# Layer 1 of a recommendation tower: pair factors placed by on-chip transfers instead of selection matmuls

### What is the reference?

```python
e = stack([tbl_f[ids[:, f]] for f in range(39)], axis=1)        # (512, 39, 16)
X0 = Xi = e
for W in (W0, W1):                                              # (39*39, 128), (39*128, 128)
    z = einsum('bmd,bnd->bdmn', X0, Xi)
    Xi = einsum('bdp,po->bod', z.reshape(b, d, -1), W)
    res.append(Xi)
z = sum(concatenate(res, axis=1), axis=-1)                      # (512, 256)
h = maximum(concatenate([z, dense_ctx], axis=1) @ W_top1 + b_top1, 0)
h = maximum(h @ W_top2 + b_top2, 0)
y = h @ W_top3                                                  # all in fp32
```

### What does the change do?

Pairs of fields (m, m + d) are ordered by their distance d. A tile's embeddings are copied by VectorE and ScalarE into `ext`, 123 rows (6 + 3 x 39) that repeat the fields with period 39, and 16 fp32 transposes per tile turn them into `turned`. The right factors of a pair tile are 117 consecutive rows of `turned` from row k, the left factors three blocks of 39 rows from it; transfers from SBUF to SBUF bring them to the partitions on which VectorE multiplies. The selection matmuls and the split into three bf16 parts are gone. The products of a group come as one chunk of 78 rows x 512, multiplied unsplit as full fp32, and three chunks of 117 x 1024, split as before. The first tile goes group by group like the others. W0 is brought into the new order at the start by matmuls with 0/1 matrices that VectorE makes. The embeddings of two tiles instead of four are kept, and a gather waits for the copy of the tile two before it. A tile is extended and transposed at the start of the last group of the tile before.

```diff
-            def select(s):
...
-                nc.tensor.matmul(ps_sel[s % AHEAD][0:rows, :], pick,
-                                 parts_t[p % 2][:, g * GB:(g + 1) * GB, :].rearrange("r b d -> r (b d)"),
-                                 start=True, stop=True).then_inc(s_sel, 1)
...
+STEP = KT
+BACK = STEP - 1
+ROWS0 = 2 * NF
+TURNED = R + BACK
+EARLY = 32
+CHUNKS = 4
+NR = 6
+NH = 3
+NL = 2
+NE = 2
+def tiles_of(i):
+    return (0,) if i == 0 else (2 * i - 1, 2 * i)
+def turns_first(q):
+    return q % GROUPS == GROUPS - 1 and q < GS - 1
...
+            def load_left(q):
+                t, g = divmod(q, GROUPS)
+                if q >= NL:
+                    sp.wait_ge(s_prod, (q - NL + 1) * CHUNKS)
+                for i in range(3):
+                    sp.dma_start(left[q % NL][i * NF:(i + 1) * NF, :],
+                                 turned[t % 2][BACK + STEP * i:BACK + STEP * i + NF, g, :],
+                                 ).then_inc(s_left_in[q % NL], 16)
+            def load_right(c):
+                q, i = divmod(c, CHUNKS)
+                t, g = divmod(q, GROUPS)
+                rc = split_index(c)
+                if rc >= NR:
+                    sp.wait_ge(s_lo, rc - NR + 1)
+                for n, k in enumerate(tiles_of(i)):
+                    sp.dma_start(right[rc % NR][0:R, n, :], turned[t % 2][k:k + R, g, :]).then_inc(s_right_in[rc % NR], 16)
+            for q in range(GS):
+                if q % GROUPS == 0:
+                    sp.wait_ge(s_turned_a, 2 * (q // GROUPS + 1))
+                    sp.wait_ge(s_turned_d, 2 * (q // GROUPS + 1))
+                load_left(q)
+                for i in range(1, CHUNKS):
+                    load_right(q * CHUNKS + i)
...
+            def extend_d(t):
+                if t:
+                    dve.wait_ge(s_turn, 4 * t)
+                for f0, f1, there in ((0, EARLY, s_gather_early[t]), (EARLY, NF, s_gather[t])):
+                    dve.wait_ge(there, 16 * (f1 - f0))
+                    for i in range(3):
+                        last = nc.vector.tensor_copy(ext_fields(f0, f1)[:, i, :, :], emb_fields(t, f0, f1))
+                last.then_inc(s_ext_d, 1)
...
+                nc.vector.tensor_tensor(right[rc % NR][0:R], right[rc % NR][0:R],
+                                        left[q % NL][0:R, :].unsqueeze(1).to_broadcast([R, 2, COLS]),
+                                        ALU.mult).then_inc(s_prod, 1)
...
+            for q in range(GS):
+                for i in range(CHUNKS):
+                    c = q * CHUNKS + i
+                    if i == 0 and turns_first(q):
+                        extend_d(q // GROUPS + 1)
+                        take_turned_d(q // GROUPS + 1)
+                    split_lo(c + 2)
+                    if q > 0 and i < 2:
+                        spread(q - 1, 2 * i)
+                        spread(q - 1, 2 * i + 1)
+                    if i == 2 and mlp_tile(q) is not None:
                         add_ctx(mlp_tile(q))
+                    multiply(c + 3)
...
+            def layer1(c):
+                q, i = divmod(c, CHUNKS)
+                x = x_bank(q)[:, :]
+                if i == 0:
+                    if q >= 2:
+                        pe.wait_ge(s_x1, q - 1)
+                    pe.wait_ge(s_prod, c + 1)
+                    nc.tensor.matmul(x, wr_plain[:, :], prod0[q % 2][:, :], start=True, stop=False).then_inc(s_l1, 1)
                     return
+                rc = split_index(c)
...
+                pe.wait_ge(s_hi, rc + 1)
+                for n, k in enumerate(tiles_of(i)):
+                    nc.tensor.matmul(x, wr[:, k, 1, :], hi[0:R, n, :], start=False, stop=False)
+                    nc.tensor.matmul(x, wr[:, k, 0, :], hi[0:R, n, :], start=False, stop=False)
+                pe.wait_ge(s_lo, rc + 1)
+                for n, k in enumerate(tiles_of(i)):
+                    last = nc.tensor.matmul(x, wr[:, k, 0, :], lo[0:R, n, :], start=False, stop=(k == KT - 1))
+                last.then_inc(s_l1, 1)
...
+            for q in range(GS):
+                if turns_first(q):
+                    turn_tile(q // GROUPS + 1)
+                for i in range(CHUNKS):
+                    c = q * CHUNKS + i
+                    if q > 0 and i == 0:
                         turn_e(q - 1)
+                    layer1(c)
+                    if q > 0:
+                        if i == 1:
                             turn_x1(q - 1)
+                        if i >= 2:
+                            interact(q - 1, 2 * i - 4)
+                            interact(q - 1, 2 * i - 3)
+                    part = layer2_part(c)
                     if part:
                         layer2(*part)
```

More of the change, by code:

```diff
@@ L76, in prep_of @@
[L76 to L109, removed]
@@ L112, in left_from @@
[L112 to L135, removed]
@@ L177, in cin_tower, with turn_entries, field @@
+def mlp_tile(q):
+    return q // GROUPS - 1 if q % GROUPS == GROUPS - 1 and q >= GROUPS else None
+def turn_entries():
+    return [entry for q in range(GS) for entry in [("e", q, 0)] + [("z", q, j) for j in range(SUB)]]
+def field(m):
+    return (m - BACK) % NF
 def cin_tower(nc, A, out):
@@ L184, in sem, with windows @@
             return ctx.enter_context(nc.semaphore(name))
+        def windows(ap, offset, *dims):
+            return bass.AP(ap.tensor, ap.offset + offset, [ap.ap[0]] + [list(d) for d in dims])
         ident = sb("ident", [P, P])
[L188 to L191, removed]
+        sel = sb("sel", [NF, SELS, P], BF16)
+        sel_m = sb("sel_m", [NF, NF], BF16)
         own = sb("own", [P, BB])
[L193 to L200, removed]
+        onehot = sb("onehot", [P, SELS, WIN], BF16)
+        wr_plain = sb("wr_plain", [ROWS0, O])
+        wr = sb("wr", [R, KT, 2, O], F32R)
         w1 = sb("w1", [P, NF, O])
@@ L210, in cin_tower @@
         ids = sb("ids", [P, TILES, NF], I32)
[L211 to L214, removed]
+        emb = sb("emb", [P, NE, NF * D])
+        ext = sb("ext", [P, TURNED, D])
+        turned = [sb(f"turned{p}", [TURNED, GROUPS, COLS]) for p in range(2)]
+        left = [sb(f"left{p}", [R, COLS]) for p in range(NL)]
+        prod0 = [sb(f"prod0{p}", [ROWS0, COLS]) for p in range(2)]
+        right_all = sb("right", [P, NR * 2, COLS])
+        right = [right_all[:, 2 * p:2 * p + 2, :] for p in range(NR)]
+        prod_hi_all = sb("prod_hi", [P, NH * 2, COLS], F32R)
+        prod_hi = [prod_hi_all[:, 2 * p:2 * p + 2, :] for p in range(NH)]
+        prod_lo_all = sb("prod_lo", [P, NH * 2, COLS], F32R)
+        prod_lo = [prod_lo_all[:, 2 * p:2 * p + 2, :] for p in range(NH)]
+        x1t_sb = [sb(f"x1t_sb{p}", [P, COLS]) for p in range(2)]
+        x1_sb = [sb(f"x1_sb{p}", [P, SUB, O]) for p in range(2)]
+        diag = [sb(f"diag{p}", [P, SUB, BB, MX]) for p in range(2)]
         z_sb = [sb(f"z_sb{p}", [P, MX, TILE]) for p in range(2)]
@@ L222, in cin_tower @@
         warm = sb("warm", [1, 1])
[L224 to L230, removed]
+        spare = right_all[:, :, :].rearrange("p a b -> p (a b)")
@@ L232, in cin_tower @@
+        spare_hi = prod_hi_all[:, :, :].rearrange("p a b -> p (a b)")
+        spare_lo = prod_lo_all[:, :, :].rearrange("p a b -> p (a b)")
+        w0 = spare[:, 0:KT * O]
+        w0_mirror = spare[:, KT * O:2 * KT * O]
+        met = [spare[:, 2 * KT * O + p * STEP * R:2 * KT * O + (p + 1) * STEP * R] for p in range(2)]
+        w0_parts = spare_hi[:, 0:2 * KT * O].rearrange("p (k h o) -> p k h o", h=2, o=O)
+        place = [spare_lo[:, p * STEP * R:(p + 1) * STEP * R] for p in range(2)]
         bank = [ctx.enter_context(nc.psum_tensor(f"bank{n}", [P, 512], F32)) for n in range(8)]
-        ps_sel = bank[0:AHEAD]
@@ L234, in cin_tower @@
-        ps_x = bank[3:5]
+        ps_x = bank[0:2]
+        ps_turn = bank[2:5]
         ps_mlp = bank[5]
[L236 to L241, removed]
+        ps_tile = bank[6:8]
+        ps_place = bank[0:7]
+        ps_onehot = bank[7]
+        ps_last1 = [bank[n][:, 0:TILE] for n in (6, 7, 0, 1)]
+        ps_last2 = bank[2:2 + M2]
+        ps_last_y = bank[4]
+        turn_order = turn_entries()
@@ L268, in cin_tower @@
         s_wt = sem("s_wt")
+        s_ps_onehot = sem("s_ps_onehot")
+        s_onehot = sem("s_onehot")
         s_w0_sum = sem("s_w0_sum")
         s_w0_hi = sem("s_w0_hi")
-        s_w0_parts = sem("s_w0_parts")
-        s_ones = sem("s_ones")
-        s_gather = [sem(f"s_gather{p}") for p in range(PREPS)]
-        s_zero = sem("s_zero")
-        s_hi = sem("s_hi")
[L276 to L286, removed]
+        s_w0_lo = sem("s_w0_lo")
+        s_met = sem("s_met")
+        s_place = sem("s_place")
+        s_placed = sem("s_placed")
+        s_wr_a = sem("s_wr_a")
+        s_wr_d = sem("s_wr_d")
+        s_own = sem("s_own")
+        s_ones = sem("s_ones")
+        s_gather_early = [sem(f"s_gather_early{t}") for t in range(TILES)]
+        s_gather = [sem(f"s_gather{t}") for t in range(TILES)]
```

(211 more changed lines are left out.)

447 lines of the change are left out of this document (73 added, 374 removed).

### Where does the old version spend its time?

One profiled execution on the slowest core, in us unless ns is written; L12 is line 12 of the kernel. 1 busy time (PEld: TensorE's weight loads), 2 busy tenths in 40 slices (PEclk: granted clock), 3 DMA queues, 4 the chain that ended last, 5 costly groups with the idle time before them and its releaser, 6 DMA issues. The chain is left out here.

```text
span 308.0 us, 3796 instructions
## 1 busy us (share of the span) xinstructions
PE 228.8 (74%) x1240; PEld 167.5 (54%) x1240; DVE 196.0 (64%) x306; ACT 171.3 (56%) x281; POOL 153.3 (50%) x160
## 2 busy tenths in 40 slices
PE   0710000259997975999983999999499999999697
PEld 0300000225553633988862666886377788887496
DVE  2250000569998735699969799987969796876200
ACT  1210000488887797366678478668656766466503
POOL 5777777777777787777777777730000000000000
PEclk9999999999999899799998699999989999999999
DMA  5980000000000000000000000000000000000000
GB/s 124 409 308 7 7 7 6 5 6 6 11 7 6 6 6 8 7 10 6 7 6 9 6 7 9 6 4 2 0 0 2 2 0 2 0 0 2 0 2 0
DMA packets 7866, 7.88 MB, mean 26 GB/s; under 512 B 4061, under 2 KB 6685, under 8 KB 7720
## 3 DMA queue, kind: packets, MB, share of 16 engines
q1 hardware_dynamic: 2856, 6.36, 5.7%
q0 software_dynamic: 4992, 1.29, 3.9%
HBM read 7.64 MB, written 0.00 MB: 25 GB/s over the span
## 5 line engine op out<-in xcount | busy, mean ns | idle before, releaser
L342 POOL DMA_INDIRECT emb<-in_tbl,ids x156 | 153.1, 982 | 49.9 <-issue 47.2
L550 DVE TENSOR_TENSOR pairs<-bank,left 128x512 f32<-128x512 f32 (+1 forms) x112 | 76.6, 685 | 22.6 <-PE bank L705 16.9
L381 ACT CAST pairs_hi<-pairs 128x512 fp32r<-128x512 f32 (+1 forms) x104 | 65.0, 625 | 19.0 <-DVE pairs L550 17.3
L563 DVE TENSOR_TENSOR pairs_lo<-pairs,pairs_hi 128x512 fp32r<-128x512 f32 x88 | 60.1, 683 | 2.3 <-ACT pairs_hi L381 1.9
L395 ACT COPY z_sb<-bank 128x320 f32<-128x320 f32 x64 | 44.6, 724 | 21.7 <-PE bank L758 21.3
L768 PEld LDWEIGHTS bank<-z_sb,w 128*128 128x128 f32 x312 | 43.4, 200 | 6.6 <-ACT z_sb L395 2.0
L758 PE MATMUL bank<-diag,x_sb 128*128 128x320 f32 x128 | 44.1, 439 | 2.9 <-ACT z_sb L395 2.9
L768 PE MATMUL bank<-z_sb,w 128*128 128x128 f32 x312 | 44.9, 286 | 0.8 <-ACT z_sb L395 0.8
L726 PE MATMUL bank<-pairs_hi,w_lo 128*128 128x512 f32 x68 | 40.5, 596 | 0.0
L705 PE MATMUL bank<-parts_t,sel 117*128 117x512 bf16 x96 | 35.5, 393 | 3.7 <-DVE parts_t L536 3.4
L682 PE MATMUL bank<-ident,parts 128*117 128x128 bf16 x64 | 5.3, 247 | 43.3 <-DVE parts L530 43.0
(11 more groups left out here) (73 smaller groups left out, 264.9 us busy)
## 6 DMA issues: line engine op xcount, KB each, us to landing
emb<-in_tbl,ids POOLq DMA_INDIRECT x156, 2.3
w<-in_w SPq DMA_DIRECT2D x1, 2496.0 KB, 12.8
wt<-in_wt SPq DMA_DIRECT2D x2, 512.0 KB, 13.5
w0f<-in_w0f SPq DMA_DIRECT2D x1, 448.0 KB, 4.6
w0f_mirror<-in_w0f_mirror SPq DMA_DIRECT2D x1, 448.0 KB, 5.3
w<-in_w SPq DMA_DIRECT2D x1, 448.0 KB, 6.0
w_mirror<-in_w_mirror SPq DMA_DIRECT2D x1, 448.0 KB, 6.8
sel_first<-in_sel_first SPq DMA_DIRECT2D x1, 409.5 KB
```

What stands on the lines that cost most here:

```text
L342: nc.gpsimd.indirect_dma_start(out=emb[:, t, f * D:(f + 1) * D], out_offset=None, in_=A[f"tbl_{f}"], in_offset=bass.IndirectOffsetOnAxis(a ...
L381: nc.scalar.copy(pairs_hi[n % PRING][0:r, :], pairs[n % PRING][0:r, :]).then_inc(s_pairs_hi, 1)
L550: nc.vector.tensor_tensor(pairs[n % PRING][0:r, :], sel_bank("right", n)[0:r, :], left[l % 2][0:r, :], ALU.mult).then_inc(s_pairs, 1)
L563: nc.vector.tensor_tensor(to[n % PRING][r0:r, :], pairs[n % PRING][r0:r, :], pairs_hi[n % PRING][r0:r, :].bitcast(F32), ALU.subtract).then ...
```

### How long did it take before?

| | before |
|---|---|
| median of 3 runs | 310.43 us (309.55 to 311.15) |
| profiled execution | 309.8 us, span 308.0 us |
| mean granted TensorE clock | 0.972 |
| PE (TensorE) busy | 228.8 us, 74% |
| PEld (weight loads, beside PE) | 167.5 us, 54% |
| DVE (VectorE) busy | 196.0 us, 64% |
| ACT (ScalarE) busy | 171.3 us, 56% |
| POOL (GpSimd) busy | 153.3 us, 50% |
| DMA | 7.88 MB moved, mean 26 GB/s |

### Faster or slower?

New time over old: 1.0548, so slower.

| | before | changed |
|---|---|---|
| median | 310.47 us (309.55 to 311.15) | 327.33 us (326.88 to 328.13) |
| ratio | | 1.0548, 95% interval 1.0514 to 1.0582 |
| span of the profiled execution | 308.0 us | 325.5 us |
| POOL (gather) busy | 153.3 us | 184.8 us |
| DVE busy | 196.0 us | 187.7 us |

What follows compares the result with a forecast made beforehand. The gather was to set the pace until near 204 us; then 5 us of transposes, five groups of 11 to 13 us and a 21 us end: 285 us at best, 297 likely, 8 in 10 between 283 and 313.

Steps and rivals of the forecast that it cites:

- The gather is unchanged ... the last ends near 204 us: GpSimd's gather: 48 fields still take 61 us, a tile 49 us, so the last gather ends near 204 us.
- After the last gather 5 us of transposes, five groups of 11 to 13 us and an end of 21 us (81 to 91 us): Stretch after the last gather: these parts follow it, the end as before, giving 285 us at best, 297 likely.
- VectorE about 11 us per group instead of 13: VectorE per group: 13 product and remainder blocks of at most 0.69 us instead of 14, and no 4.4 us copy.
- TensorE about as much as before, some 49 us per tile: TensorE: selection matmuls go; sixteen transposes (3.7 us) per tile and one 0.9 us full-fp32 matmul per group come.
- Transfers hidden: Transfers of factors inside SBUF: they run two groups ahead and should be hidden; no time added.
- The other side, in-order queues stalling TensorE 2 us per group to 320 us: In-order queues with transfers in the chain stall TensorE over the last thirteen groups, giving 320 us; slower had 0.19.

### Why was the prediction wrong?

The prediction was 297 us, 283 to 313, with 0.73 on faster; the kernel took 327.3 us against 310.5 before. Two of its steps failed: that the gather stays as it was, and that less work on VectorE makes a group of 32 samples shorter. Mending either alone leaves the kernel no faster than before (315.7 and 337.0 us); both together gave 302.3 us.

**Main cause.** The new form of layer 1 gives VectorE products with both factors in SBUF, where the old one had one factor in PSUM. A gather that starts while such a product runs waits for its end: the 156 gathers took 184.6 us instead of 153.1, the last ended at 234.8 instead of 203.4 us, and each tile's transposes, which stand in every engine's order before the last group of the tile before, waited for it. With the second operands of VectorE's products and remainders taken from PSUM (and the left factors and rounded products left out as operands), the gathers took 154.3 us and the kernel 315.7 us: the hold-up is worth 11.6 us. The three stretches from one layer-1 result to the next that hold a tile's transposes show it: 22.8, 20.3 and 20.3 us in the changed kernel, 17.7, 17.4 and 17.4 us with the operands in PSUM.

**Second cause, hidden behind the first.** VectorE takes the remainder of a chunk (the product less its rounding) right after making its product, so it stands idle while ScalarE rounds, some 1.1 us at 45 of the 48 chunks and 50.1 us in all. A group without transposes takes 12.6 us at that pace, whatever TensorE could do. With this order repaired, the next product made ahead of the remainder, as well as the operands in PSUM the kernel took 302.3 us: 13.4 us less again. The two are not independent: the order repaired alone made the kernel slower, 337.0 us, since VectorE, now without the pauses, held the gathers up for longer (195.8 us).

**The steps of the prediction, one by one.**

- *"The gather is unchanged ... the last ends near 204 us"*: the first step that failed. It ended at 234.8 us. The trace of before had the warning: of 23 gathers that started while VectorE took a remainder, with two operands in SBUF, 16 were late, and of those beside products with one operand in PSUM none of 41. The prediction counted those VectorE operations only by their length.
- *After the last gather 5 us of transposes, five groups of 11 to 13 us and an end of 21 us (81 to 91 us)*: right for the changed kernel, where it was 90.7 us (325.5 less 234.8). But the last gather is not on the longest path when it ends on time. With the operands in PSUM the last gather ended at 204.6 us, as predicted, and 111.8 us came after it (316.4 less 204.6, in an execution 2.5 us above the median): VectorE's round of product, rounding and remainder had become the longer way. So a right gather term alone would still have left the prediction outside its range. With both causes out 96.5 us came after the last gather (300.1 less 203.6); the time, 302.3 us, lies in the predicted range by the width of the range and not by this sum. The predicted 297 us also lies above the top of its own sum, 204 + 91 = 295 us.
- *VectorE about 11 us per group instead of 13*: right as work (30.3 of 45 us busy instead of 38.7), wrong as pace, and the second step that failed: a group without transposes takes 12.6 us. The kernel before makes the next product between a product and its remainder and waits 1.9 us for the rounding in all; in the changed kernel the remainder stands next in line. The diff's loop shows it; the prediction added up busy times and did not follow one chunk through the two engines.
- *TensorE about as much as before, some 49 us per tile*: near, but low. The full-fp32 matmul of a group took 1.4 us (22.5 us for 16) instead of the 0.9 predicted. In the run with both causes out, where TensorE holds 52% of the chain, a tile takes 55.8 and then 52.1 us (between the layer-1 results of groups 5, 9 and 13, counted from 0).
- *Transfers hidden*: right in the changed kernel. Without the right factors' transfers after the second group the time was 328.5 us, no less; VectorE waited for transfers of factors 6.9 us in all, at the start. With both causes out they are not all hidden: transfers of all kinds hold 5% of the chain and the queue that issues them 3%.
- *The other side, in-order queues stalling TensorE 2 us per group to 320 us*: the right direction and half of the truth, but the queue that stalled was VectorE's and not TensorE's, the gather was not in it, and it had a chance of only 0.19.

The lower mean granted clock of TensorE (0.911 instead of 0.972) is not the cause: executions of the changed kernel took 326.9 us at 0.832 and 327.3 us at 0.911, and those with both causes out 301.9 us at 0.869 and 302.1 us at 0.966.

### To carry to other kernels

When a change moves an operand from PSUM to SBUF, look for what else starts beside that operation: a gather on GpSimd can wait for it, and a queue with a fixed pace that ended in good time can become the one that everything waits for. Follow one piece of work through all its engines in the order in which their programs stand; busy shares do not show a round trip, and 50 us of it fit into an engine that is busy 58% of the time. And where removing one suspect wins less than its delay, look for a second limit just behind it before dropping either: here the repair of VectorE's order cost 9.7 us with the gathers held up and won 13.4 us once they were free.

### What did the runs show of the hardware?

A gather that starts 0.06 us or more after the beginning of a VectorE operation with both operands in SBUF ends 0.82 us after that operation (unless it began in the operation's last 0.1 us, or meets another such operation right behind), where it takes 0.94 us when it runs free; products of 1.21 us in the changed kernel made gathers of up to 1.98 us, and one product behind another of up to 2.56 us. A gather that started within 0.03 us of the operation's beginning was not held (31 of 31 beside the changed kernel's remainders); the operation then took 1.27 us instead of 1.22. Between 0.03 and 0.06 us the runs have too few cases to say. With one operand in PSUM the same operations held none: of 65 gathers that started in products and remainders of the kernel with both causes out, one took over 0.96 us (0.97), and all together lost 0.4 us. The time per operation is the same (1.21 us for 117 x 1024).

The Trainium skill, SBUF — State Buffer, section "Who interferes with whom", says that a VectorE instruction with two SBUF inputs contends with a GpSimd instruction that reads SBUF, and calls the shared port pair an exclusive lock. This case agrees for gathers, whose indices lie in SBUF, that start 0.06 us or more behind the operation; where the two start within 0.03 us of each other, the gather gets through and the operation loses only some 0.04 us, far less than the gather's own 0.94. The same section says that an operation of two tensors was not seen to stall transfers that GpSimd issues, and infers that making descriptors needs only the write side; for gathers the measurement decides otherwise: 37 of the 38 that started in a product with both operands in SBUF were late, by 31.6 us together.
